# Scores for the row maxima taken two groups ahead, and GpSimd's inverse roots placed between gathers and behind a spread

## The edit

Three things change, and no arithmetic.

1. Period p takes all six chunks of scores by query from group p + 2. Chunks 3 to 5 of group 1 move ahead of period 0, and `split_maxima(p + 2)` closes period p on VectorE. `turn_maxima(p + 1)` stands behind chunk 2 of the scores by key, and `move_maxima(p + 1)` near the head of VectorE's period. Ahead of period 0, VectorE's `split_fill(8)` moves in front of `maxima(1, 1)`.
2. `inverse_root(1, 0, 0)` stands between the gathers, ahead of n = 13. `inverse_root(1, 0, 1)` stands behind the spread of unit 0.
3. The spread of unit 2 waits until that of unit 1 has landed (the wait of unit 1 for unit 0 was there).

```
         def spread_unit(eng, issue, l, u, sides, done):
...
-            if u == 1:
-
-                wait_spread(eng, l, 0)
+            if 1 <= u < 3:
+
+                wait_spread(eng, l, u - 1)
...
+            inverse_root(0, 0, 0)
             for l in range(2):
-                inverse_root(l, 0, 0)
-                inverse_root(l, 0, 1)
+                if l == 0:
+                    inverse_root(0, 0, 1)
                 spread_unit(pool, nc.gpsimd, l, 0, (1,), spread_by_pool[0])
+                if l == 1:
+                    inverse_root(1, 0, 1)
...
+                            if n == 13:
+                                inverse_root(1, 0, 0)
...
                     for c in range(NB):
                         scores_by_key(p, c)
-                        if c < 3 and p + 1 < NG:
-                            scores_by_query(p + 1, 3 + c)
-                        if c == 3 and p >= 1:
-                            weigh_values(p - 1, (0,))
-                        if c == 4 and p + 2 < NG:
-                            scores_by_query(p + 2, 0)
-                        if c == 5:
+                        if c in (0, 1, 3, 4, 6, 8) and p + 2 < NG:
+                            scores_by_query(p + 2, (0, 1, None, 2, 3, None, 4, None, 5)[c])
+                        if c == 2:
                             if p + 1 < NG:
                                 turn_maxima(p + 1)
                             if p >= 1:
+                                weigh_values(p - 1, (0,))
+                        if c == 5:
+                            if p >= 1:
                                 weigh_values(p - 1, (1, 2, 3))
...
-                        if c == 6 and p + 2 < NG:
-                            scores_by_query(p + 2, 1)
-                        if c == 8:
-                            if p >= 1:
-                                turn_context(p - 1)
-                            if p + 2 < NG:
-                                scores_by_query(p + 2, 2)
+                        if c == 7 and p >= 1:
+                            turn_context(p - 1)
```

More of the change, by code:

```diff
@@ L1059, in _ @@
                 maxima(1, 0)
+                split_fill(8)
                 maxima(1, 1)
-                split_fill(8)
                 maxima(1, 2)
                 split_fill(9)
+                for c in range(3, NA):
+                    maxima(1, c)
+                split_maxima(1)
                 for p in range(NG):
-                    if p + 1 < NG:
-                        for c in range(3, NA):
-                            maxima(p + 1, c)
-                        split_maxima(p + 1)
                     if p + 2 < NG:
@@ L1073, in _ @@
                     if p + 2 < NG:
-                        maxima(p + 2, 1)
+                        for c in range(1, 5):
+                            maxima(p + 2, c)
                     if p == NG - 1:
@@ L1081, in _ @@
                     if p + 2 < NG:
-                        maxima(p + 2, 2)
+                        maxima(p + 2, 5)
+                        split_maxima(p + 2)
                     if p in (0, 2):
@@ L1416, in turn_maxima @@
                     else:
+                        pe.wait_ge(mT_ready[l], g)
                         pe.wait_ge(ctx_ready[l], g - 2)
@@ L1439, in turn_context @@
                     pe.wait_ge(mT_ready[l], min(g + 3, NG))
-                    if g + 3 > NG:
-                        pe.wait_ge(ctx_ready[l], g)
+                    pe.wait_ge(ctx_ready[l], g)
                     for i in range(TB):
@@ L1461, in _ @@
                 scores_by_query(1, 0)
+                scores_by_query(1, 1)
                 fill(10)
-                scores_by_query(1, 1)
+                scores_by_query(1, 2)
+                scores_by_query(1, 3)
                 fill(11)
-                scores_by_query(1, 2)
+                scores_by_query(1, 4)
+                scores_by_query(1, 5)
                 for p in range(NG):
```

## The computation

```
h = _layernorm(x, axis=-1) * (1 + ca) + sa
x = x + ga * attention(h)          # softmax(q k / sqrt(16), causal) v, then Wo
h = _layernorm(x, axis=-1) * (1 + cb) + sb
x = x + gb * mixture(h)            # top_k experts, their two matmuls, weighed sum
```

## The kernel as it stood

| what | us |
|---|---|
| time, median of 3 runs | 688.21 |
| lowest and highest | 688.04, 690.91 |
| the profiled execution's own time | 689.88 |
| its span, first to last instruction | 688.0 |
| TensorE busy (share of the span) | 512.7 (75%) |
| VectorE busy | 354.0 (51%) |
| ScalarE busy | 246.7 (36%) |
| GpSimd busy | 238.5 (35%) |

### One profiled run, no edit

One profiled execution on the slowest core, in us unless ns is written; L12 is line 12 of the kernel. 1 busy time (PEld: TensorE's weight loads), 2 busy tenths in 40 slices (PEclk: granted clock), 3 DMA queues, 4 the chain that ended last, 5 costly groups with the idle time before them and its releaser, 6 DMA issues.

```text
span 688.0 us, 10117 instructions
## 1 busy us (share of the span) xinstructions
PE 512.7 (75%) x3124; PEld 336.2 (49%) x3125; DVE 354.0 (51%) x832; ACT 246.7 (36%) x546; POOL 238.5 (35%) x236
## 2 busy tenths in 40 slices
PE   4986779977759985080868859873669999999970
PEld 3453446546347773040535436552536666666640
DVE  4447586555452331345585737466934444444434
ACT  1415446641122321030254436531424444444430
POOL 2213130010033321702131430046047777777650
PEclk9999899997557998576898989995689999999995
DMA  7686160272034321324970750373023544444436
GB/s 273 85 99 89 23 127 12 66 288 78 0 123 145 102 84 61 101 42 56 134 110 18 109 215 3 127 320 112 0 62 64 81 77 80 81 76 76 70 45 191
DMA packets 34858, 67.21 MB, mean 98 GB/s; under 512 B 6628, under 2 KB 27572, under 8 KB 33928
## 3 DMA queue, kind: packets, MB, share of 16 engines
q0 software_dynamic: 14496, 31.08, 25.1%
q1 hardware_dynamic: 20040, 35.64, 17.1%
q10 hardware_dynamic: 288, 0.05, 0.0%
HBM read 38.92 MB, written 14.96 MB: 78 GB/s over the span
## 4 chain that ended last, share of the span: by engine, by line
PE 35%; DVE 8%; DMA 6%; ACT 2%; issue 1%; POOL 0%; SPq 0%; POOLq 0%; DVEq 0%; ACTq 0%
PE bank L1564 12%; PE bank L1585 6%; DMA big<-mT 3%; PE bank L1430 2%; PE bank L1381 2%; PE bank L1401 2%; DVE mx L1024 2%; PE bank L1561 2%; PE bank L1546 1%; PE bank L1573 1%; DMA sums<-ptm,token 1%; PE bank L1384 1%; DMA big<-parts 1%; PE bank L1404 1%; PE bank L1304 1%
## 5 line engine op out<-in xcount | busy, mean ns | idle before, releaser
L1024 DVE TENSOR_REDUCE mx<-bank 128x4 f32<-128x512 f32 (+2 forms) x96 | 97.9, 1043 | 74.9 <-PE bank L1384 74.6
L756 ACT ACTIVATE ptm<-bank 128x512 f32<-128x512 f32 x160 | 92.0, 597 | 76.6 <-PE bank L1404 73.1
L1564 PE MATMUL bank<-big,ptm 128*128 x280 | 111.8, 523 | 0.0
L632 POOL DMA_INDIRECT ptm<-token_rows,token x70 | 68.9, 984 | 101.8 <-DVE token L1193 52.3
L1401 PE MATMUL bank<-big 98*128 98x128 bf16 (+3 forms) x256 | 67.0, 312 | 27.7 <-DMA big<-mT 21.6
L1381 PE MATMUL bank<-big 96*128 96x128 bf16 (+3 forms) x256 | 65.0, 319 | 29.1 <-DMA big<-parts 21.9
L641 POOL DMA_INDIRECT sums<-ptm,token x47 | 74.5, 1584 | 31.8 <-ACT ptm L831 30.6
L430 POOL DMA_DIRECT2D big<-parts x72 | 38.5, 542 | 120.0 <-DVE parts L953 64.1
L1585 PE MATMUL bank<-big,ptm 128*128 (+1 forms) x280 | 73.0, 383 | 0.0
L1564 PEld LDWEIGHTS bank<-big,ptm 128*128 128x128 f32 x280 | 51.8, 199 | 26.0 <-issue 23.2
L1235 DVE TENSOR_SCALAR tok<-bank 128x256 f32<-128x256 f32 x47 | 20.0, 424 | 84.6 <-PE bank L1564 84.6
(11 more groups left out here) (173 smaller groups left out, 832.7 us busy)
## 6 DMA issues: line engine op xcount, KB each, us to landing
big<-parts POOLq DMA_DIRECT2D x72, 128.0 KB, 5.5
big<-in_moe_dram SPq DMA_DIRECT2D x1, 6144.0 KB, 18.9
big<-in_moe_dram POOLq DMA_DIRECT2D x1, 4096.0 KB, 16.3
big<-in_moe_dram SPq DMA_DIRECT2D x1, 3456.0 KB, 12.5
big<-parts SPq DMA_DIRECT2D x24, 128.0 KB, 5.0
results<-ptm SPq DMA_DIRECT2D x23, 128.0 KB, 1.7
sums<-zeros SPq DMA_DIRECT2D x2, 1152.0 KB, 7.6
modbc<-modulation_rows SPq DMA_DIRECT2D x2, 1024.0 KB, 9.3
```

The costliest lines, as they stand in the source:

```text
L632: nc.gpsimd.indirect_dma_start(out=xt[:, i % 4, :], out_offset=None, in_=xs[l][:, :], in_offset=bass.IndirectOffsetOnAxis(ap=token[:, i:i ...
L756: nc.scalar.activation(dst, src, ACT.Exp).then_inc(b_exp[l], 1)
L1024: nc.vector.tensor_reduce(mx[:, g % 2, :].rearrange("p (j i) -> p j i", j=HG)[:, j0:j0 + n, i], a_view(c), AX.X, ALU.max).then_inc(a_max[l ...
L1564: last = nc.tensor.matmul(dst, xtT[:, off % 2, k, :], moe_w1(l, k, e), start=False, stop=(k == KD - 1))
```

## A guess before measuring

Attention was taken to run at TensorE's pace, with time to win in its waits for rows and unit 0. Gains of 4.3 + 8.0 + 6.5 + 14.5 = 33.3 us gave a median of 655 us, range 646 to 669.

## On the chip

New time over old: 0.9638, so faster.

| | before | after |
|---|---|---|
| median time, us | 689.56 (688.04 to 691.53) | 665.39 (663.10 to 668.38) |
| the profiled execution's own time, us | 689.88 | 663.10 |
| its span, us | 688.0 | 661.3 |

The changed kernel is faster: the ratio is 0.9638, with a 95% interval from 0.9590 to 0.9686, a gain of 24 us by the medians and of 26.7 by the spans. The forecast was 655, a gain of 33.3; its range, 646 to 669, holds the time.

What follows compares the result with a forecast made beforehand.

Steps and rivals of the forecast that it cites:

- Part 1: Between the layers: with the first inverse root between the gathers, normalising starts 4.3 us earlier.
- Part 2: Ahead of the second layer's first scores: the second root behind unit 0's spread lets unit 0 land earlier, 8.0 us.
- the row with twelve DMAs: First layer's profile: with twelve DMAs in flight, 15.3 us from SyncE's first issue to unit 1's release; applied to unit 0.
- Part 3: First layer's attention: periods 1 and 3 start earlier and period 3 gets shorter, in all 6.5 us.
- The last step: First layer's period 3: with VectorE's backlog hidden in the wait ahead, it takes 9.6 us instead of 11.5, gaining 1.9.
- Part 4: Second layer's attention: group 4's rows leave ahead of the 4 MB, so periods 4 and 5 start earlier, 14.5 us.
- the step from period 4 to period 5: Second layer: period 4 starts at 391.5, period 5 at 402.4, when the 4 MB beside group 5's rows have landed.
- Rows behind the weights again: Second layer: late period 3 sends group 4's rows behind the 4 MB, +6.7 us, 662; chance 0.15.
- Unit 2 no earlier: Both layers: unit 2's second side limits its spread, period 1 keeps its start, +5.8 us, 661; chance 0.11.
- GpSimd held up by VectorE: Between the layers: unit 0's DMAs issue only once VectorE is done, gain 2.9 instead of 12.3 us, 664; chance 0.07.
- Rows pass the spread: Both attentions: SyncE's rows take turns with GpSimd's queue, period 1 about 2 us earlier, 649; chance 0.05.
- VectorE the bound: Both attentions: handing over the split beyond 2.5 us of slack costs some 14 us per us, 697; chance 0.04.

Runs made afterwards that it cites:

- roots: Kernel before with only the two inverse roots moved (between the gathers; behind unit 0's spread), attention order unchanged: 678.41 us, ratio 0.9822.
- mult: Changed kernel with GpSimd's multiplications in the second layer started only once group 5's maxima are split: 663.67 us, ratio 0.9609.
- split11: Changed kernel with the last fill split one period sooner in the second layer, so unit 3 comes earlier: 667.06 us, ratio 0.9667.
- ahead: Changed kernel with both inverse roots back where they stood before: 675.86 us, ratio 0.9794.
- send: Changed kernel with SyncE sending group 3's rows ahead of the modulation rows' broadcast in the first layer: 665.37 us, ratio 0.9638.
- hold: Changed kernel with 14 unused matmuls put ahead of period 1's scores by key in both layers: 661.68 us, ratio 0.9574.
- best: Changed kernel with the edits of mult and hold, plus 40 unused matmuls ahead of the second layer's first scores: 659.17 us, ratio 0.9548.
- root1: Kernel before with only the first inverse root moved between the gathers: 687.28 us, ratio 0.9961.
- nowait: Changed kernel without the wait of unit 2's spread for unit 1's landing: 665.91 us, ratio 0.9634.

## Review

### Why the prediction was right, and where it was off

**What bounds the kernel** was read rightly: the waits for rows and the wait for unit 0 were what could be won, and the middle periods took 9.68 us, 0.1 more than before.

**Part 1** forecast 4.3 us and gave 3.7 in the changed kernel: the statistics are ready at 279.83 and the normalising starts at 281.65, 11.0 us earlier than before, of which 7.3 had been gained ahead of it. The root stood where the step put it, right behind the thirteenth gather, and began at 280.56. The missing 0.6 us are GpSimd's: the gather ended 0.5 us behind the statistics, where the step had it 0.7 ahead of them.

**Part 2** forecast 8.0 and gave 8.0: the first scores stand at 308.29, 19.0 us earlier, less the 11.0. Unit 0 landed 14.9 us after SyncE's first DMA at 293.36, as the row with twelve DMAs, 15.3, had said. roots gives both parts 11.9 us by themselves, from the statistics on. Stretch 2 fell by 13.6 because the first mixture also took 1.9 us less in this profile, which no edit explains.

**Part 3** forecast 6.5 and gave 5.4 in this profile; that it is so near is partly luck, as stretch 1 scatters by more than the difference (it is 1.9 to 6.0 us shorter than before in the six kernels that share this first layer). The two heads came where the steps put them: period 1 at 68.87 (68.8), the modulation rows at 82.53 (82.0), period 3 at 91.96 (91.9). The last step failed: period 3 takes 10.88 us and not 9.6. The step had it that VectorE's backlog is hidden in the wait, which is true, and left out that half clock can stand behind a wait of 2.2 us: its first matmul takes 0.61 us here. In mult, split11 and ahead, with waits of 1.8 to 2.0 us, it did take 9.45, and there period 1 took 11.0. send showed that the wait and the backlog are worth about the same.

**Part 4** is the term that was mis-sized: 14.5 us forecast, 8.4 measured. Of its steps, the earlier period 1 came (period 1 starts 35.4 us behind the first scores, 33.6 by the forecast, and most of the difference is the seventh fill), and the rows of group 4 left ahead of the 4 MB and landed in 3.8 to 4.6 us, so the wait of 7.16 us is gone. From period 1 to period 4 it took 31.35 us, 30.6 by the forecast, but by another way: the forecast had three full periods and then a wait of 1.9 us for unit 3 at the head of period 4; measured were 11.02, 9.68 and 10.66 us with no wait there, and the wait for unit 3, 1.62 us, came 2 us into period 4. So this agreement is luck. What failed is the step from period 4 to period 5: 10.9 us forecast, 15.06 measured. The forecast ended that part with the remark that GpSimd's multiplications now fall beside VectorE's split, and took 0.2 us for it. They stretched the split to 4.25 us, 1.98 + 2.27, in the one place where the next turn waits for it, and TensorE's granted clock over the period was 0.77. hold and best give some 2.1 us to the clock and 2.2 to the split. The fill adds up to 1.8 (by its own length; 1.3 by the start of period 1 in ahead), and all of it makes 5.5 to 6.0 of the 6.1 us.

The price of that remark could be read from the trace of the kernel before, where the split of group 4 met the load and the multiplication behind it. VectorE, then GpSimd:

```profile
391.43 2.05 DVE L1029 TENSOR_SCALAR mneg<-mx 128x16 bf16<-128x16 f32 x1
```

```profile
392.17 1.27 POOL L586 TENSOR_TENSOR wqkv<-wo,modbc 128x512 f32<-128x512 f32 x1
```

The operation took 2.05 us instead of 0.17, ended as the multiplication did (393.48 and 393.44), and so group 4's rows went off some 1.9 us later than they could have.

**The rivals.** Rows behind the weights again: not in the changed kernel, but split11 made it, with rows that landed after up to 8.7 us and a wait of 2.49. Unit 2 no earlier: no, period 1 came as forecast. GpSimd held up by VectorE: no, its six DMAs were issued in 3.35 us beside VectorE's splits; it was the other way round, in another place. Rows pass the spread: no, group 1's rows landed after 6.0 us behind unit 2's spread. VectorE the bound: not in the middle periods; in send it is, for one period. Two of the forecast's sums are off by a rounding: the rows that pass give 650 rather than 649, and the upper end, with the two likeliest late cases, is 670 rather than 669. Neither changes anything here.

**The median** lies 10.4 us above the forecast and the span 6.6. The rest is that the profiled execution was the fastest of four; two of the others took 667 to 668 us. In profiles with the same first layer its length differs with the clock at the heads of periods 1 and 3, so I take that for the cause, but the other executions have no trace to show it.

### What to carry to other kernels

When a stall is taken away, look at what its neighbours did in that time without anybody waiting: here GpSimd's bulk arithmetic, which had held one of them for 2.05 us before, slid over two short VectorE operations that gate the next period, and made them twelve times as long (4.25 us instead of 0.35). A TensorE wait costs more than its length when the clock is low behind it; matmuls that nobody reads, put in the wait, bought 3.7 us by the medians here (hold) for four lines. And small transfers that a chain waits for should leave well ahead of a bulk load: moving the load only moved the late rows to the next group.

### What was not expected of the hardware

**A short operation takes the length of a long one beside it.** GpSimd's two additions to `x` in the changed kernel, by the view of their line (shortest, median and longest in ns, first and last start):

```profile
L602 POOL TENSOR_TENSOR x<-x,tmp x2: 2347/2347/2347, 375.8 to 378.1; 128x1024 f32<-128x1024 f32 x2
```

VectorE's first operation of the split starts at 376.23 and ends at 378.21, as the first addition ends (375.84 + 2.35 = 378.19); the second ends at 380.52, as the second does. In split11, where all of it lies 8.5 us earlier, the ends agree again: 369.74 and 372.04 against 369.7 and 372.0. A reduction of VectorE from PSUM beside GpSimd's L598 in the same stretch took 1.22 us, as ever. The Trainium skill, "SBUF — State Buffer", section "SBUF: two separate sides", says that the port pair which VectorE and GpSimd share is an exclusive lock held for a whole instruction, and that the other side blocks fully; for VectorE it names operations with two inputs from SBUF and those in a mode that uses two ports. The ends of these rows agree with it to 0.1 us; which mode the first operation, with its one input, ran in no run shows. The forecast had used this section for GpSimd's DMAs, where the trace did not bear its strict reading out (six were issued in 3.35 us beside VectorE's splits).

**The clock behind a wait differs by more than the wait.** After 17.77 us of waiting the seventh fill ran at full clock (before, and likewise root1, and ahead after 17.81), after 8.84 us too (roots), and after 9.5 to 9.8 us it took 3.7 us or more (at 0.54 in the changed kernel) in each of the seven kernels that have both halves of the change and no unused matmuls there. Period 1 of the first layer took 9.45 us in the changed kernel and 11.0 in send, mult and nowait, with waits of 2.30, 2.26, 2.31 and 1.86 us ahead of it. So the length of the wait ahead doesn't decide it, and none of the runs tells what does.

**Rows of 4 KB are slow only in company.** They landed after 1.7 us on idle queues, after 6.0 behind twelve DMAs of a unit's spread, and after up to 8.1 beside the 4 MB (best; up to 10.4 before), although they go out on another engine's queue.
